# Rounding to the FP6 grid inside ScalarE's divisions instead of in a VectorE pass

### What is the reference?

```python
x = x + layernorm(attn(layernorm(x)))     # gated delta rule, 16 heads of 32, x is (8, 2048, 512)
x = x + layernorm(ffn(layernorm(x)))

def ffn(x, weight, bias):                 # both operands quantised in blocks of 32
    xq, xs = mx_quantize(x)
    wq, ws = mx_quantize(weight)
    return (xq * xs) @ (wq * ws).T + bias

def mx_quantize(t):
    scales = maximum(max(abs(blocks)) / 7.5, 1e-30)      # per block of 32
    q = nearest_on_grid(blocks / scales, FP6_E2M3_GRID)  # a tie goes to the lower value
    return q, scales
```

### Which lines change?

ScalarE's division reads the normalised values and writes the 8-bit tile itself, with the tie's nudge as its bias. The last two of the 16 instructions each raise the semaphore, so its count per group stays the same. VectorE's slot 9 keeps only the convolution. The rounding of the last groups, after the loop, is not touched.

```diff
                 for b in range(D // C):
-                    part = z_q[:, n, C * b:C * b + C]
-                    last = act.activation(part, part, ACT.Copy, scale=inv_scale[:, n, b:b + 1])
-                last.then_inc(s.sem, 1)
+                    part = slice(C * b, C * b + C)
+                    made = act.activation(grid_q[:, n, part], z_q[:, n, part], ACT.Copy, bias=TIE_DOWN,
+                                          scale=inv_scale[:, n, b:b + 1], saturate=False)
+                    if b >= D // C - 2:
+                        made.then_inc(s.sem, 1)
...
                 def last_part(n):
                     if n == 0 and end:
                         return (norm_x1_stats(g3),)
-                    if n in (6, 9):
-                        return quantise_both(g3, {6: range(0, 3), 9: (4,)}[n])
+                    if n == 6:
+                        return quantise_both(g3, range(0, 3))
                     return ()
```

### What does the profiler show before the change?

One profiled execution on the slowest core, in us unless ns is written; L12 is line 12 of the kernel. 1 busy time (PEld: TensorE's weight loads), 2 busy tenths in 40 slices (PEclk: granted clock), 3 DMA queues, 4 the chain that ended last, 5 costly groups with the idle time before them and its releaser, 6 DMA issues.

```text
span 664.8 us, 32882 instructions; the slowest of 8 cores (655.1 to 664.8 us)
## 1 busy us (share of the span) xinstructions
PE 556.5 (84%) x14475; PEld 384.4 (58%) x14475; DVE 539.1 (81%) x1292; ACT 306.7 (46%) x891; POOL 292.9 (44%) x411
## 2 busy tenths in 40 slices
PE   1277548968899798999999999998999999959995
PEld 0154326756675586658755776576656865635542
DVE  1686898889898889789988988899799979965563
ACT  2247141753275537643674367434843583223332
POOL 4004444043856535551756174627372555261442
PEclk9987868977999889999999999998999999968999
DMA  6700000012000200000200020002000100020001
GB/s 179 236 1 1 1 33 2 4 35 68 2 5 3 68 3 3 4 3 19 83 4 4 20 82 5 3 20 81 5 3 13 58 4 3 19 82 4 21 33 47
DMA packets 10324, 21.05 MB, mean 32 GB/s; under 512 B 963, under 2 KB 963, under 8 KB 10182
## 3 DMA queue, kind: packets, MB, share of 16 engines
q1 hardware_dynamic: 10182, 18.95, 8.7%
HBM read 14.75 MB, written 4.19 MB: 28 GB/s over the span
## 4 chain that ended last, share of the span: by engine, by line
PE 41%; DVE 32%; ACT 11%; issue 10%; POOL 4%; DMA 1%; POOLq 0%; SPq 0%; DVEq 0%; ACTq 0%
DVE acc L1043 7%; DVE outer L1130 7%; DVE inv L1134 7%; PE bank L510 6%; ACT z_q L836 6%; PE bank L603 5%; PE bank L511 5%; PE bank L512 5%; PE chain_ps L557 4%; PE bank L623 4%; PE o_ps L557 3%; PE bank L545 3%; PE state_ps L557 2%; ACT acc L724 2%; POOL k_norm L1457 2%
## 5 line engine op out<-in xcount | busy, mean ns | idle before, releaser
L1043 DVE SCALAR_TENSOR_TENSOR acc<-bank,params,acc 128x255 f32<-128x255 f32 (+2 forms) x288 | 118.7, 470 | 0.0
L1134 DVE TENSOR_TENSOR inv<-inv,outer 128x30 f32<-128x30 f32 (+14 forms) x240 | 88.6, 369 | 8.0
L1130 DVE TENSOR_TENSOR outer<-inv 128x30 f32<-128x30 f32 (+14 forms) x240 | 88.7, 370 | 6.8
L759 ACT ACTIVATE u_sb<-chain_ps 128x128 f32<-128x128 f32 x64 | 17.9, 280 | 116.6 <-PE chain_ps L557 116.6
L603 PE MATMUL bank<-w_o,o_gated 128*128 128x512 f32 x128 | 67.1, 641 | 4.5 <-DVE acc L1043 3.2
L623 PE MATMUL bank<-w_f,late_rows 128*128 128x512 f32 x128 | 63.1, 617 | 0.0
L545 PE MATMUL bank<-kq 32*32 32x64 f32 x2048 | 56.5, 223 | 2.0 <-issue 1.9
L1461 POOL TENSOR_TENSOR kv_tok<-v_tok,k_norm 128x1024 f32<-128x1024 f32 x8 | 15.3, 1912 | 84.9 <-issue 84.9
L1489 POOL TENSOR_TENSOR o_rstd<-o_var,minus_half 128x16 f32<-128x16 f32 x16 | 46.5, 2917 | 10.6 <-DVE o_var L1156 10.5
L545 PEld LDWEIGHTS bank<-kq 32*32 32x32 f32 x2048 | 35.7, 106 | 24.9 <-issue 24.3
L755 ACT ACTIVATE rhs<-chain_ps 128x128 f32<-128x128 f32 x64 | 17.5, 274 | 68.9 <-PE chain_ps L557 68.9
(11 more groups left out here) (183 smaller groups left out, 1516.0 us busy)
## 6 DMA issues: line engine op xcount, KB each, us to landing
x_in<-in_x_dram SPq DMA_DIRECT2D x8, 512.0 KB, 4.1
late_rows<-in_x_dram SPq DMA_DIRECT2D x7, 512.0 KB, 5.1
out_dram<-late_rows SPq DMA_DIRECT2D x12, 256.0 KB, 2.1
late_rows<-in_L_attn_Wk_dram SPq DMA_DIRECT2D x4, 256.0 KB, 6.1
late_rows<-in_L_attn_Wq_dram SPq DMA_DIRECT2D x4, 256.0 KB, 7.7
late_rows<-in_L_attn_Wv_dram SPq DMA_DIRECT2D x4, 256.0 KB, 8.9
late_rows<-in_L_attn_Wg_dram SPq DMA_DIRECT2D x4, 256.0 KB, 9.4
z_q<-in_L_ffn_weight_dram SPq DMA_DIRECT2D x2, 512.0 KB, 7.4
```

The lines of the kernel that those rows point to most:

```text
L1043: dve.scalar_tensor_tensor(a[:, m, lag:], b[:, m, 0:G - lag], conv_w[:, t, 2 * half + m, j:j + 1], a[:, m, lag:], ALU.mult, ALU.add).then_ ...
L1130: dve.tensor_tensor(o, inv[:, j + 1:, j:j + 1].broadcast_to([P, n, j]), inv[:, j:j + 1, 0:j].broadcast_to([P, n, j]), ALU.mult).then_inc(s ...
L1134: dve.tensor_tensor(inv[:, j + 1:, 0:j], inv[:, j + 1:, 0:j], o, ALU.add).then_inc(s.sem, 1)
```

### How fast was the old version?

| | |
|---|---|
| time, median of 3 runs | 668.94 us (668.32 to 669.07) |
| span of the profiled execution, slowest core | 664.8 us (cores 655.1 to 664.8) |
| TensorE matmul busy | 556.5 us (84%) |
| VectorE busy | 539.1 us (81%) |
| ScalarE busy | 306.7 us (46%) |
| GpSimd busy | 292.9 us (44%) |
| ScalarE divisions, line 836 | 224 instructions, 48.9 us, 316 ns each |
| chain that ended last | PE 41%, DVE 32%, ACT 11%, issue 10% |

### Faster or slower?

The edit saved 1.1% of the run time.

The kernel after takes 661.64 us (661.10 to 663.56, 4 runs) against 669.01 us beside it; ratio 0.9894, interval 0.9858 to 0.9929. A second comparison gave 664.23 against 668.29 us, ratio 0.9937 (0.9909 to 0.9965). So the gain is 0.6 to 1.1%: 7.4 us in one comparison, 4.1 in the other. Times are medians of all runs of a kernel; in some runs a die shows a lower clock and takes longer, and the ratios leave those out, so a ratio can differ a little from that of the two medians.

A forecast was written before the change was run, and what follows sets the result against it. TensorE and VectorE together were taken to bound the kernel. Five full bodies at 1.0 to 1.1 us and two weight bodies at 1.0 to 1.5 us, 7 to 8 us off 668.9, gave 661.5 us, range 656 to 667.5.

The forecast's parts named there:

- Slot 9 holds 2.3 us of VectorE's time: VectorE before the convolution: two rounding passes and a 0.88 us wait for ScalarE's divisions, 2.3 us in all per body.
- Only about 1.1 us a body survives: Fourth Gram block: VectorE needs TensorE's matmuls, done near 411.1 against 412.24 before, so about 1.1 us reaches the inverse.
- The cap: Limit on the gain in each body: VectorE's work on the fourth Gram block must await TensorE's matmuls, done near 411.1.
- TensorE regains its 0.64 us of idle time before the output projection: First output-projection matmul: TensorE regains 0.64 us at once, the rest where it waits for the inverse.
- The divisions cost the same in 8 bits: ScalarE's 32 divisions keep their pitch of 0.22 us, 3.49 us for 16, with an 8-bit output.
- The rival: ScalarE: divisions 0.04 us longer, 1.3 us a body, 9 us in all, about 672 us; slower kernel given 0.06.
- GpSimd's earlier input: GpSimd gets its input some 1 us sooner, off the path.
- Five full bodies at 1.0 to 1.1 us and two weight bodies at 1.0 to 1.5 us: Sum over the seven loop bodies, TensorE less loaded in the two weight bodies: 7 to 8 us of 668.9.
- The drain is unchanged: End of the kernel: the drain stays as it was, since it rounds on VectorE as before.

### Why was the prediction right, and what it missed?

The change takes 14 rounding passes, two in each of seven loop bodies, from VectorE and lets ScalarE's divisions write the 8-bit values. The kernel went from 669.01 to 661.64 us (ratio 0.9894) in one comparison and from 668.29 to 664.23 us (0.9937) in a second. The forecast was 661.5 us, with 656 to 667.5 as its range.

**The main cause.** VectorE's slot 9, between the third and the fourth Gram block, became 1.0 us shorter in each body: 37.3 us in seven bodies before, 30.3 after. From the fourth block VectorE runs straight into the inverse that closes the body, whose own length stayed (226.7 and 226.4 us). With both the wait for ScalarE and two passes of the same size, whose output nobody reads, put back on VectorE, and the divisions still in 8 bits, slot 9 took 37.4 us and the kernel 667.50 us against 667.63 before: all the gain was gone. With the wait alone the kernel took 664.65 us (ratio 0.9975), with the passes alone 663.15 us (0.9948); they brought back 4.0 and 4.1 us of slot 9's 7.05. So the standing in wait and the engine's work each hold up the slot by a little over half of the gain; the two overlap, and neither alone explains it.

**Slot 9 holds 2.3 us of VectorE's time.** Right: the convolution came 2.25 us a body sooner, 15.7 us in seven bodies.

**Only about 1.1 us a body survives, since VectorE then waits for TensorE's fourth Gram block.** Right, and shown: 1.0 us did. VectorE's new wait takes 0.8 us a body; another 0.3 us is lost because the small addition behind the third block got slower, which the prediction did not have. It put the end of the block's matmuls near 411.1 us, where the rows give 410.9 (410.49 + 0.42). With that block issued ahead of the gate projection instead of interleaved, the changed kernel took 657.57 us (ratio 0.9864 to the kernel before), and slot 9 24.2 us. The same order without the change took 670.86 us against 668.29. The cap exists only once VectorE is early.

**TensorE regains its 0.64 us of idle time before the output projection.** Right: TensorE's wait for the convolution, 1.6 to 4.5 us a core between 150 and 550 us before, is absent from all eight cores of the trace after. What that alone was worth was not measured.

**The divisions cost the same in 8 bits.** Right: 319 ns against 316, 49.0 us in all against 48.9. The rival, a slower kernel by 0.04 us a division, did not come. Its 9 us on top of the forecast 661.5 would be 670.5 us, not the 672 it was given.

**GpSimd's earlier input is off the path.** Right: with that input still early and slot 9 refilled, nothing was gained (ratio 1.0014, 0.9990 to 1.0038).

**Five full bodies at 1.0 to 1.1 us and two weight bodies at 1.0 to 1.5 us.** This step failed in part. (Its terms add up to 7.0 to 8.5 us, not 7 to 8.) Mean over eight cores, the two weight bodies gave 0.9 and 1.05 us, full bodies 3, 4 and 7 gave 0.9, 1.1 and 1.1, but bodies 5 and 6 gave 0.0 and -0.3; in a second trace -0.35 and -1.4. The sum took slot 9's gain as the body's. In bodies 5 and 6 TensorE stops for 0.7 to 4.4 us without waiting for another engine, before the change as after it, and in many of them its clock then falls to the 1.2 GHz level: one core's body 5 had a 2.4 us stop and took 71.71 us, another's had 0.7 us and took 67.06. The stops ended when a block of instructions had come in (see the last section). The two traces after had 8 and 10 of 16 such bodies below full clock, the one before 4. The clock is not all of it: in the first trace after, the cores at full clock took 0.7 us less for body 5 and 0.1 us less for body 6 than those at full clock before. All seven bodies together fell by 4.8 us (472.0 to 467.2) in the first trace and by 2.6 in the second, against 7.05 in slot 9. The 7.4 us of the first comparison matches the forecast sum better than the bodies of its trace do, and the second comparison gave 4.1 us: that the time came within 0.2 us of the forecast is in part luck. Why more bodies lose clock after the change was not isolated. Across the eight traces the count runs from 2 to 10 of 16, and it was 9 in the kernel before with nothing but the Gram block's order changed, so the difference may be chance.

**The drain is unchanged.** Right: 80.2 us behind the last inverse before, 80.0 after.

### What carries over to other kernels?

When a pass leaves an engine, read from the timeline when the next input of that engine is ready: here 2.25 us came free in a slot, and 1.0 us of it reached the next block; most of the rest was spent waiting for the other engine's output. A wait of 0.9 us in front of a pass can be worth as much as the pass (4.0 and 4.1 us brought back in the slot); test the two apart before the gain is put down to busy time. After such a change look for the new wait, since an order that was indifferent before (1.0029) can pay behind it (from a ratio of 0.9894 or 0.9937 to 0.9864, and 6.0 us in the seven bodies).

### What did the runs show of the hardware?

- A VectorE pass of 128x512 from 32 to 8 bits took 412 to 429 ns in all 442 cases of the eight traces in which no GpSimd instruction ran beside it. Beside GpSimd's two-input mask multiplication of the Gram blocks the median of 382 cases was 750 ns, from 415 to 1017. Even the 128x6 addition at the convolution's head took 144 to 169 ns in all 1802 cases without a GpSimd instruction beside it, and 0.51 to 0.68 us in slot 9 of the changed kernel, of the one with the passes put back and of the one with the block issued first, with that multiplication beside it. The delay moves to whichever operation stands there, which is part of why taking the pass out freed less than its length. The Trainium skill, "GPSIMD Engine Reference", section "Specifications", says that GpSimd shares its SBUF interfaces with VectorE and contends with those of its instructions that run in a two-port mode or have two inputs in SBUF. The addition has two inputs in SBUF, and the trace agrees for it; which mode the pass runs in no trace shows, and no run here takes GpSimd's work away.
- The stops of TensorE end when instructions come in. In the eight traces, bodies 1 to 7, TensorE stood 440 times for more than 0.8 us without a wait for another engine, and in 436 of them it went on 1.1 to 1.7 us after a 16 KB packet of the DMA queue for instructions (q8) had landed; for a random moment the share is 14%, as for the 368 stops in which it did wait for an engine (50 of them). On core 1 in body 5 of the first trace after, the packet took from 384.05 to 385.85 us and TensorE went on at 387.16. In body 6 of the second trace after, core 2, TensorE waited 4.40 us; its packet ran from 458.0 to 459.0 us. Busy time around that stop:

```profile
447.78:455.80 8.02, 8.02 (x202) 6.75 (x200) 7.52 (x15) 3.69 (x11) 4.60 (x12) 1.00 0.31 77
455.80:460.20 4.40, 0.02 (x3) 0.00 (x0) 4.37 (x16) 1.75 (x6) 3.00 (x2) 1.00 0.44 162
460.20:463.60 3.40, 3.38 (x61) 2.53 (x62) 3.25 (x8) 1.50 (x3) 3.40 (x2) 0.58 0.02 5
```

  The granted clock was 1.00 during the stop and 0.58 behind it. The DMA engines moved 162 GB/s in it, for a 512 KB input. That such a transfer holds the packet back would fit and was not tested; on core 1 above the transfers came ahead of the stop (DMA share 0.76, then 0.00 during it).
